# Row-normalised similarity from centred keys, and batch 0's queries and keys by groups of heads, in a two-layer attention and expert kernel

**Profile.** The page is one execution under the profiler, slowest core; times in us unless marked ns, Lnnn a source line. Parts: engine busy times, 40 slices in busy tenths (PEclk is TensorE's granted clock), DMA queues, the critical chain, the costliest instruction groups (busy, mean ns, idle before and its releaser), DMA issues.

```text
span 1391.3 us, 19232 instructions
## 1 busy us (share of the span) xinstructions
PE 1196.5 (86%) x6422; PEld 871.8 (63%) x6422; DVE 769.5 (55%) x1531; ACT 519.8 (37%) x1169; POOL 471.7 (34%) x525
## 2 busy tenths in 40 slices
PE   0798999887999987899998789998449999999990
PEld 0566777655877765677775567776336666666660
DVE  6574666578677768668866856654542222222220
ACT  1584322566422167542227644221222333333320
POOL 2520233640033463012446211121025555555530
PEclk9999999998999999999999899999759999999995
DMA  7002231000242100223300021642519999999947
GB/s 273 1 1 102 94 122 67 0 1 31 101 159 95 63 1 1 94 98 104 122 32 1 1 94 64 230 159 112 236 48 295 356 363 344 351 356 349 264 56 136
DMA packets 45745, 186.98 MB, mean 134 GB/s; under 512 B 6556, under 2 KB 9628, under 8 KB 31204
## 3 DMA queue, kind: packets, MB, share of 16 engines
q1 hardware_dynamic: 30804, 146.13, 27.6%
q0 software_dynamic: 14864, 39.85, 12.6%
HBM read 155.26 MB, written 34.90 MB: 137 GB/s over the span
## 4 chain that ended last, share of the span: by engine, by line
PE 68%; DVE 17%; ACT 4%; POOL 4%; issue 3%; DMA 2%; DVEq 0%; SPq 0%; POOLq 0%; ACTq 0%
PE PS L2148 13%; PE PS L1683 10%; PE PS L1685 9%; PE PS L1684 9%; PE PS L2164 4%; PE PS L1743 3%; PE PS L2168 3%; ACT P L801 2%; DVE NM L1227 2%; PE PS L2138 2%; PE PS L1762 2%; PE PS L1702 2%; DMA WRAW<-in_ffn 1%; POOL XN L644 1%; PE PS L1988 1%
## 5 line engine op out<-in xcount | busy, mean ns | idle before, releaser
L2148 PE MATMUL PS<-WE,XGT 128*128 128x384 f32 x512 | 195.2, 505 | 1.5 <-DVE HM L1660 0.8
L801 ACT ACTIVATE P<-PS,NM 128x512 f32<-128x512 f32 (+3 forms) x256 | 132.2, 535 | 51.0 <-DVE NM L1227 49.8
L672 POOL CAST HH<-HID 128x512 fp32r<-128x512 f32 x44 | 37.0, 841 | 330.9 <-DVE HID L1554 326.7
L1683 PE MATMUL PS<-XTH,WHI 128*128 128x512 f32 x352 | 141.1, 401 | 2.8 <-DVE WLO L1497 2.8
L925 ACT ACTIVATE WHI<-WRAW 128x1280 fp32r<-128x1280 f32 x44 | 56.1, 1274 | 220.4 <-DMA WRAW<-in_ffn 220.4
L1685 PE MATMUL PS<-XTH,WLO 128*128 128x512 f32 x352 | 138.1, 392 | 0.0
L1684 PE MATMUL PS<-XTL,WHI 128*128 128x512 f32 x352 | 137.9, 392 | 0.0
L1227 DVE TENSOR_REDUCE NM<-PS 128x2 f32<-128x1024 f32 (+2 forms) x96 | 98.6, 1041 | 47.0 <-PE PS L1692 46.5
L2148 PEld LDWEIGHTS PS<-WE,XGT 128*128 128x128 f32 x512 | 88.2, 192 | 57.9 <-issue 23.5
L1743 PE MATMUL PS<-ident,P 128*128 128x128 f32 x640 | 99.8, 294 | 22.7 <-ACT P L801 12.8
L1667 DVE COPY HMT<-PS 128x256 f32<-128x256 f32 x64 | 27.1, 424 | 163.9 <-PE PS L2157 163.9
(11 more groups left out here) (286 smaller groups left out, 2727.5 us busy)
## 6 DMA issues: line engine op xcount, KB each, us to landing
WE<-in_we SPq DMA_DIRECT2D x64, 1152.0 KB, 8.0
WRAW<-in_ffn SPq DMA_DIRECT2D x44, 1060.0 KB, 4.9
acc<-HN SPq DMA_DIRECT2D x17, 256.0 KB, 6.6
XIN<-in_x SPq DMA_DIRECT2D x4, 1024.0 KB, 5.6
out<-X SPq DMA_DIRECT2D x4, 1024.0 KB, 4.5
out<-acc POOLq DMA_DIRECT2D x1, 4096.0 KB, 22.9
hx<-HN SPq DMA_DIRECT2D x3, 1152.0 KB, 4.5
CTX<-in_ctx SPq DMA_DIRECT2D x4, 256.0 KB, 2.9
```

What stands on the lines that cost most here:

```text
L801: act.activation(prob(t, n), PS[:, c0:c0 + (t + 1) * P], ACT.Exp, bias=NM[:, c:c + 1], accum_out=SSUM[:, c:c + 1]).then_inc(S["p_ready"], 1)
L1683: pe.matmul(dst, a[0], b_[0], start=first, stop=False, **kw)
L2148: mm = pe.matmul(bank(2 + s % 2, 0, 2 * F1), XGT[s % 2][:, k, :], WE[s][:, k * 2 * F1:(k + 1) * 2 * F1], start=(k == 0), stop=(k == KC - 1))
```

**Old kernel.**

| what | value |
|---|---|
| runs | 1395.74, 1395.26, 1390.02 us; median 1395.26 us |
| profiled execution | 1393.19 us, span 1391.3 us |
| TensorE (PE) matmul busy | 1196.5 us, 86% of the span |
| VectorE (DVE) busy | 769.5 us, 55% |
| ScalarE (ACT) busy | 519.8 us, 37% |
| GpSimd (POOL) busy | 471.7 us, 34% |
| chain that ended last | PE 68%, DVE 17%, ACT 4%, POOL 4% |
| experts, from about 1031 us | PE busy 315.34 of 321 us |

**Reference program.**

```python
# x (4, 512, 512), ctx_512 (4, 512, 128): four batches of 512 rows
x = x + _L0_xattn_ref(_layernorm(x), ctx_512, ctx_512, ...)   # 16 heads, rms norm, rotation, causal softmax, w_out
x = x + _L0_ffn_ref(_layernorm(x), ...)                       # gated FFN of width 1376 with low-rank experts
x = x + _L1_xattn_ref(_layernorm(x), ctx_512, L1_xattn_W_k, L1_xattn_b_k, gamma, beta)
x = x + _L1_ffn_ref(_layernorm(x), ...)                       # 64 experts, top 8 of them

def _L1_xattn_ref(p, k_v, W_k, b_k, ln_gamma, ln_beta):
    kv = k_v @ W_k.T + b_k
    out = jnp.einsum('bij,bjd->bid', p, kv)
    sim = jnp.einsum('bid,bjd->bij', out, kv) * 512 ** (-0.5)
    mu = jnp.mean(sim, axis=-1, keepdims=True)
    var = jnp.var(sim, axis=-1, keepdims=True)
    sim = (sim - mu) * jax.lax.rsqrt(var + 1e-6) * ln_gamma + ln_beta
    return jax.nn.softmax(sim, axis=-1)
```

**Change tried.** Keys are centred (their mean over the 512 rows taken off), so a row of sim has mean zero, and its variance is the quadratic form of the row of o1 with the keys' covariance, COV. Rows are transposed without normalisation; their inverse deviation comes in later, in the scale of sim. The products of the FFN's last ranks move behind the first transposes of the next batch. In batch 0 queries are made by group of heads, the first with ScalarE's help, the others inside the attention; the splits of three weights move into that attention too, from VectorE to GpSimd.

```diff
+    RANKS = (3, 0, 1, 2)
# turning order of the ring beside a tail
             if tail and g == 1:
-                order += [("sim", 0, "a")]
+                order += [("var", "d")]
+            if tail and g == 2:
+                order += [("sim", 3, "d")]
...
             if tail and g == 1:
-                order += [("sim", 1, "a")]
+                order += [("vrow", "d")]
...
# GpSimd
-            for t in range(NT):
-                front_q(0, t, FIRST_QAB[t % len(FIRST_QAB)])
-            first_group(0)
...
+                pool.wait_ge(S["kv_ps"], 1 + b + 1)
+                pool.tensor_tensor(KVT[:, :], KVT[:, :], gam[:, :], ALU.mult).then_inc(S["gam_ready"], 1)
...
+            for i, (low, raw, high) in enumerate(((bdL, bd_raw, bdH), (acL, ac_raw, acH), (woL, wo_raw, woH))):
+                pool.wait_ge(setup_act, SPLITS + i + 1)
+                pool.tensor_tensor(low[whole], raw[whole], high[whole], ALU.subtract).then_inc(setup_pool, 1)
...
                 first_group(a)
-                power(b, 3)
-                normed(b, 3, XN, "xn3_ready")
                 pool.wait_ge(S["stack_T"], 1 + 5 * (a + 1))
                 stacks(a * G + 1, 1)
+                power(b, 3)
# ScalarE
+            def first_stacks():
+                act.wait_ge(S["f_dve"], FIRST["scaled"])
+                for t in range(NT):
+                    query_rows(t, 0, P)
+                act.activation(KS[...], KR[:, :, cols(0, HD)]..., ACT.Copy).then_inc(setup_act, 1)
+                for t in range(NT):
+                    query_rows(t, P, C)
+                act.wait_ge(S["q_ready"], 1 + 1)
+                for n in range(HPG):
+                    act.activation(qs[:, :, 0, :, :].bitcast(F32R), qin, ACT.Copy).then_inc(setup_act, 1)
...
-                act.activation(KVT[:, :], bank(0), ACT.Identity, bias=bk_col[:, 0:1]).then_inc(S["kv_act"], 1)
+                act.activation(KVT[:, :], bank(0), ACT.Identity, bias=bk_col[:, 0:1],
+                               accum_out=key_sum[:, :]).then_inc(S["kv_act"], 1)
+                act.activation(key_shift[:, :], key_sum[:, :], ACT.Copy, scale=-1.0 / T).then_inc(S["kv_act"], 1)
+                act.activation(KVT[:, :], KVT[:, :], ACT.Identity, bias=key_shift[:, 0:1]).then_inc(S["kv_act"], 1)
...
+                        act.activation(COV[:, :], bank(0, 0, P), ACT.Copy, scale=1.0 / T).then_inc(S["cov_sb"], 1)
# VectorE
-            for t in range(NT):
-                front_q(0, t, FIRST_QAB[t % len(FIRST_QAB)])
-            front_k(0)
+            front_scales(0, lambda: fstep(first_keys(0, HD, ...)))
+            first_query(0, 0)
+            low_keys()
+            first_query(0, 1)
+            for n in range(HPG):
+                low_query(n)
+            sig(first_keys(HD, CKV, (XW, QA, QB)), "k_ready", 1)
             dve.wait_ge(setup_loaded, SETUP_LOADED)
-            setup(dve.tensor_tensor(woL[:, :, :], wo_raw[:, :, :], woH[:, :, :], ALU.subtract))
...
+            def first_query(g, part):
+                sl = first_columns(g)
+                if part == 0:
+                    fstep(dve.tensor_tensor(first[0], X[:, :, sl], wq_bc[:, sl]..., ALU.mult))
+                    fstep.post(first_turned(first[1], 0, HD, cq, 0, HD))
+                else:
+                    fstep.post(first_turned(first[2], ROT, HD, sq, 0, ROT))
+                    fstep(first_turned(first[2], 0, ROT, sq, ROT, HD))
+                    sig(dve.tensor_tensor(QR[:, :, sl], first[1], first[2], ALU.add), "q_ready", g + 1)
...
+            def weighted(src, name, value):
+                sig(dve.tensor_tensor(Y[:, NT - 1, :], src, OT1[:, :], ALU.mult), name, value)
+            def similarity_variances(b, src, done):
+                inverse_root(b, 3)
+                done(dve.tensor_tensor(sm[3][:, :], src, sm[5][:, :], ALU.mult))
+                step(dve.tensor_tensor(sm[2][:, :], sm[3][:, :], sm[5][:, :], ALU.mult))
+                sig(dve.tensor_scalar(sm[0][:, :], sm[2][:, :], 0.0, EPS_SIM, ALU.max, ALU.add), "norm_in", NORMS * b + 4)
+            def similar(t, src):
+                return dve.scalar_tensor_tensor(out=Y[:, t, :], in0=src, scalar=sm[4][:, t:t + 1], in1=bet[:, :],
+                                                op0=ALU.mult, op1=ALU.add)
...
# VectorE, attention: x2 (residual) and its statistics, queries of batch 0
+                if tail:
+                    x2(b, 3)
                 maximum(0, 0)
+                if tail:
+                    x2(b, 0)
                 maximum(0, 1)
+                if tail:
+                    x2(b, 1)
+                    x2(b, 2)
                 for g in range(G):
+                    if g == 0:
+                        query_part(1, 0)
                     maximum(g, 2)
...
-                    if y:
-                        scaled[1] = scale_y(1, Y[:, 1, :])
...
+                    if sims:
+                        similarity_scales(b)
+                        y(0)
                     if g < G - 1:
                         stack(g + 1, 1, QST[0])
+                    query_part(g + 2, 0)
...
-                    if tail and g == 1:
-                        n = stats_y(2)
# TensorE, first group: ranks_out(b, t) is the FFN's three rank matmuls of tile t
+                stack(2)
+                stack(3)
+                    ranks_out(b, RANKS[0])
+                stack(4)
                 scores(fb * G, 0)
+                    ranks_out(b, RANKS[1])
                 scores(fb * G, 1)
+                    ranks_out(b, RANKS[2])
+                    ranks_out(b, RANKS[3])
...
+                def spread():
+                    pe.matmul(bank(turns.bank("var")), COV[:, :], OT1[:, :], ...)
+                def spread_rows():
+                    for t in range(NT):
+                        mm = pe.matmul(bank(bk, t, t + 1), Y[:, NT - 1, t * P:(t + 1) * P], one[:, :], ...)
+                def row_T(t):
+                    for k in range(KC):
+                        mm = pe.transpose(bank(bk, k * P, (k + 1) * P), X[:, t, k * P:(k + 1) * P], ident[:, :])
...
+                for k in range(KC):
+                    mm = pe.matmul(bank(0, 0, P), KV[:, k, :], KV[:, k, :], start=(k == 0), stop=(k == KC - 1))
+                mm.then_inc(S["cov_ps"], 1)
```

More of the change, by code:

```diff
@@ L177, in build @@
     sm = [sb(f"sm{i}", [P, NT]) for i in range(6)]
+    COV = sb("COV", [P, P])
+    one = sb("one", [P, 1])
+    key_sum, key_shift = sb("key_sum", [P, 1]), sb("key_shift", [P, 1])
     XN = sb("XN", [P, NT, C])
@@ L346, in build, with front_base, first_columns @@
     SETUP_LOADED = 16 * (len(CONSTANTS) + 4)
+    def front_base(fb):
+        return KSTEPS["f_dve"] * fb + KSTEPS["f_more"]
+    def first_columns(g):
+        return slice(g * P, (g + 1) * P)
+    QUERY_ROWS, KEYS_HIGH, SPLITS = 4, 5, 13
     DVE_G, POOL_G = KSTEPS["g_dve"], KSTEPS["g_pool"]
@@ L366, in build, with ranks_order @@
     FRONT_Q = (4, 5, 6, 8)
+    RANKS = (3, 0, 1, 2)
+    def ranks_order(b):
+        return range(NT) if b == B - 1 else RANKS
     def turning_order(tail):
@@ L382, in turning_order @@
             order += [("P", g, 2, 0, 1, "d"), ("P", g, 2, 1, 1, "a")]
-            if tail and g < 2:
-                order += [(("xT3", "sim")[g], 2, "a")]
+            if tail and g == 0:
+                order += [("xT3", 2, "a")]
+            if tail and g == 1:
+                order += [("sim", 0, "d")]
             if g < G - 1:
@@ L387, in turning_order @@
             order += [("P", g, 2, 2, 1, "d"), ("P", g, 2, 3, 1, "a")]
-            if tail and g < 2:
-                order += [(("xT3", "sim")[g], 3, "a")]
+            if tail and g == 0:
+                order += [("xT3", 3, "a")]
+            if tail and g == 1:
+                order += [("sim", 1, "d")]
             if tail and g == G - 1:
@@ L401, in turning_order @@
                 order += [("o1", "a")]
+            if tail and g == 1:
+                order += [("sim", 2, "d")]
         return order + [("inverse", G - 1, "o")]
@@ L630, in _ @@
             front_power(0, 2)
-            for t in range(NT):
-                front_q(0, t, FIRST_QAB[t % len(FIRST_QAB)])
-            first_group(0)
             def power(b, n, t0=0, t1=NT):
                 pool.wait_ge(S["norm_in"], 1 + NORMS * b + n)
[L637 to L645, removed]
+                dst = sm[5 if n == 3 else 1]
+                pool.tensor_tensor(dst[:, t0:t1], sm[0][:, t0:t1], mhalf[:, t0:t1], ALU.pow).then_inc(S["norm_out"], 1)
             def first_norm(a):
@@ L855, in attention @@
                         normed_T("xT3", 0)
+                    if tail and g == 2:
+                        exp_y(2)
                     exps(a, g, 3)
@@ L864, in attention @@
                         normed_T("xT3", 2)
-                    if tail and g == 1:
-                        similarity(2)
+                    if tail and g == 2:
+                        exp_y(3)
                     if g < G - 1:
@@ L874, in attention @@
```

(163 more changed lines are left out.)

277 lines of the change are left out of this document (155 added, 122 removed).

**After the run.** New time over old: 0.9707, so faster.

The changed kernel takes 1353.62 us in the median (1352.84 to 1355.74, four runs) against 1395.5 us for the kernel before (1390.02 to 1398.04, four runs): a ratio of 0.9707, with a 95% interval of 0.9677 to 0.9738. The profiled executions span 1351.7 and 1391.3 us.

What follows compares the result with a forecast made beforehand. Three stretches bound differently: TensorE idle at the start, VectorE pacing from 300 to 345 us in the middle batches, a serial last tail. 14 + 20 + 7 - 3 = 38 us off 1395.3 gives 1357 us, range 1344 to 1373.

Steps and rivals of the forecast that it cites:

- Start of batch 0: Before batch 0's first score reduction: fewer queries made first, shared with ScalarE; 19 us earlier, 5 us lost, net 14 us.
- the forecast's 28 us: Start of batch 0: predicted time of the first score reduction, near 28 us instead of 46.91 us.
- the 5: Attention of batch 0: 5 us counted lost, as some 10 us of VectorE query and key work returns there.
- Reordered rank products: Middle batches, three times: of TensorE's 2.60 us wait for the first probabilities, the reordering should win 2.3 us.
- the forecast's 20: Middle batches, three times: 6.8 us per batch from reordered rank products and VectorE's lighter load, in all 20 us.
- VectorE's passes in the last two groups: Middle batches, 300 to 345 us, paced by VectorE: eight 0.68 us similarity passes go, divisions start earlier; 4.5 us per batch.
- TensorE's extra work: Covariance, longer key chain and quadratic form: a cost to TensorE of about 3 us in all.
- Last tail: Serial tail of the last batch: statistics and scaling leave the chain, one variance chain runs beside the similarity matmuls; 7 us.

**Why the prediction was right, and where a step of it failed.**

The prediction was 1357 us, range 1344 to 1373, with 38 us to win; 1353.62 us and 41.9 us were measured. The sum was close because misses went both ways, and the measured gain itself depends on the clock of the runs that are compared: on one chip the kernel before took 1387.17 to 1389.93 us in three runs at a mean granted clock of 0.953 to 0.954 and 1395.57 to 1399.72 us in four at 0.941 to 0.943, which is 32 to 35 and 40 to 44 us above the changed kernel's 1355.30 us there. The two profiled executions, at 0.953 and 0.957, lie 39.7 us apart (1393.19 against 1353.49). The prediction counts from 1395.3 us and has no term for this; that its 38 us lies amid these figures is in part luck.

The largest single part of the gain is the start of batch 0: giving the old start back to the changed kernel costs 17.3 us (1372.56 against 1355.30 us on one chip). The rest is worth 23.0 us by the medians of that chip, 14.6 to 17.4 against the three runs of the kernel before at the higher clock. Its largest part lies in the third groups of heads of the three later attentions, 12.6 us by the traces, because VectorE paces them and has fewer passes to do.

- Start of batch 0, predicted net 14 us (19 earlier, 5 lost): 17 us. The first reduction came 19.8 us earlier (27.10 against 46.91 us), as forecast, though the forecast's 28 us was not added up from passes. Inside batch 0's attention 2.8 us of that was lost in the traces of the two kernels (lead 19.8 at the reduction, 17.0 at the last group). Against the changed kernel with the old start put back it was 4.4 us (19.9 and 15.5), close to the 5: in that execution TensorE's first group was 2.0 us shorter than in the kernel before, with the same instructions. With all queries made ahead of the reduction again, the kernel took 1363.62 us, 10.0 us more than the change's first median and 8.3 more than its second; in its trace the passes cost 10.7 us ahead of the attention and at least 3.4 inside, where VectorE had idle time. So the deferral gives some 7 to 10 of the 17 us. The other 7 to 10 us are what is left for the first group's lighter way: ScalarE's help, and GpSimd's adds and the weight splits off that path. No run separates these.
- Reordered rank products, predicted 2.3 us a batch: this step failed. The first probabilities did come 2.5 us earlier, counted from the FFN's last hidden product (6.97 against 9.47 us), but the first group then needed 1.9 us longer, since VectorE now makes the rows' statistics there, between the copies of probabilities that TensorE waits for: ahead of its first transposes of the similarity's rows TensorE waits 2.18 us for such a copy, and 0.40 us in the kernel before. With rank products and statistics put ahead again, the kernel took 1354.41 us, between the change's two medians (1353.62 and 1355.30), that wait was 0.40 us again, and batch 1 and 2 kept their first groups (24.51 and 24.49 us against 24.59 and 24.69). The wait was moved, not removed; the 2.3 us a batch, 6.9 of the forecast's 20, were not there.
- VectorE's passes in the last two groups, predicted 4.5 us a batch: 5.0 us in batch 1 (24.71 + 20.25 against 20.74 + 19.18), 4.9 in batch 2, and 6.8 in batch 3, where TensorE's granted clock before was 0.80 and 0.84 instead of 0.86 and 0.92. The mechanism held: four passes put back into the third group, 2.6 us of VectorE's time, made that group 2.1 to 3.1 us longer and the kernel 1362.09 us, 8.5 us above the change's first median and 6.8 above its second.
- TensorE's extra work, predicted 3 us in all: the second group grew by 1.4 us a batch, 4.3 in all. The quadratic form's two products and VectorE's small steps came into a group where TensorE was already busy 20.97 of 21.9 us; its busy time rose only to 21.66 of 23.4 us, so half of the growth is waiting, which the forecast of TensorE's work did not hold. That the small steps cause it was not tried. The covariance itself is 0.1 us of each stretch between attention and FFN (33.58 against 33.44 to 33.46 us).
- Last tail, predicted 7 us: the lead grew from 33.43 to 41.94 us, 8.5 us, up to the router's transposes; no run has the tail's part alone. Then 2.8 us went in this execution, mostly because the router's 32 products ran at a granted clock of 0.50 (1.2 GHz; 6.93 us) and in the kernel before at 0.91 (4.01 us). In another execution of the changed kernel they took 3.68 us, so that loss is no part of the change.

One part was not foreseen: the lead grew by 3.2 us between batch 0's attention and its FFN. The granted clock in that stretch was 0.90 before and 1.00 in the first trace of the change; in a second execution of the change it was 0.95 and the stretch 32.86 instead of 31.42 us. Four further kernels with the new start took 32.58 to 32.99 us there at 0.95 to 0.96, and the changed kernel with the old start put back 33.79 us at 0.93. So 1.2 to 1.6 us of the 3.2 is the clock of the first trace, and 0.8 to 2.0 us go with the new start; why is open. The 17.3 us of the start, by contrast, are a difference of medians on one chip.

The trace of the kernel before shows two costs in its start that the prediction did not name, in which VectorE and GpSimd slow each other:

```profile
16.52 0.75 DVE L1111 SCALAR_TENSOR_TENSOR XN<-XIN,FMV,wq_bc 128x512 f32<-128x512 f32 x1
...
19.14 1.86 DVE L1111 SCALAR_TENSOR_TENSOR XN<-XIN,FMV,wq_bc 128x512 f32<-128x512 f32 x1
19.18 1.27 POOL L593 TENSOR_TENSOR QR<-XN 128x512 f32<-128x512 f32 x1 [2.96 <-DVE XN L1108]
...
35.06 2.29 DVE L1150 TENSOR_TENSOR woL<-wo_raw,woH 128x2048 fp32r<-128x2048 f32 x1
35.19 2.42 POOL L602 CAST KS<-KR 128x256 fp32r<-128x256 f32 x1 [3.09 <-DVE KR L1130]
37.39 1.14 DVE L1151 TENSOR_TENSOR acL<-ac_raw,acH 128x864 fp32r<-128x864 f32 x1
37.79 1.31 POOL L604 TENSOR_TENSOR KS<-KR,KS 128x256 f32<-128x256 f32 x1 [0.18 <-POOL KS L602]
...
45.88 0.40 POOL L602 CAST KS<-KR 128x256 fp32r<-128x256 f32 x1 [1.34 <-PE PS L1713]
...
46.46 0.72 POOL L604 TENSOR_TENSOR KS<-KR,KS 128x256 f32<-128x256 f32 x1 [0.18 <-POOL KS L602]
```

GpSimd's adds cost VectorE directly: the same 128x512 pass took 0.75 us alone and 1.86 beside GpSimd's addition, and again 1.85 us in the next two tiles, 3.3 us in all. The Trainium skill, "GPSIMD Engine Reference", section 1, Specifications, says that GpSimd shares its SBUF interfaces with VectorE, with contention where a VectorE instruction has two SBUF inputs; the trace agrees, for the pass has two and takes 1.1 us longer. VectorE's weight splits cost GpSimd in turn: the cast and the subtraction of the stacked keys, for which TensorE waits until 39.24 us, took 2.42 and 1.31 us beside the splits of two weights, and 0.40 and 0.72 us for the next group of heads, 2.6 us less. Both costs are gone from the changed kernel's start, an estimated 6 of its 19.8 us by these rows.

**What to carry to other kernels.**

Work that must be done but not at once is cheaper inside a stage with idle time on its engine than ahead of the first result: here at least 3.4 us instead of 10.7, where VectorE was busy 35.93 of 47 us. Before counting a removed wait as won, look for the next thing in that engine's queue that the moved work now delays; 2.5 us won at one wait came back as 1.9 us in the copies behind it. Passes taken off an engine count one for one only in the group that it paces (2.6 us of passes gave 2.1 to 3.1 us there), and products added to a group in which TensorE was busy 20.97 of 21.9 us made it 1.4 us longer for 0.7 us of TensorE's time. Compare parts at like granted clocks before adding them up: the new start alone was worth 9.1 us by the medians, and 14 to 17 us between runs at like clocks.

**What the runs showed of the hardware.**

The kernel before has a spread of 12 us on one chip: three of seven runs at 1387.17 to 1389.93 us with a mean granted clock of 0.953 to 0.954, the others at 1395.57 to 1399.72 us with 0.941 to 0.943. With the start alone changed it is 6.7 us (1375.36 to 1382.08), while the kernel with the new similarity and the old start stayed within 1.1 us (1371.93 to 1373.02) in four runs at 0.955 to 0.957. What sets it was not tried.

TensorE's first work of a kernel also differs between executions of the same instructions. Eight transposes of probabilities in batch 0's first group, the kernel before, and then the kernel with only the old start kept:

```profile
50.71 1.92 PE L1743 MATMUL PS<-ident,P 128*128 128x128 f32 x8
53.30 1.92 PE L1743 MATMUL PS<-ident,P 128*128 128x128 f32 x8
```

```profile
50.38 1.05 PE L1814 MATMUL PS<-ident,P 128*128 128x128 f32 x8
51.75 1.17 PE L1814 MATMUL PS<-ident,P 128*128 128x128 f32 x8
```

The first transposes started at 39.24 and 39.32 us. The one execution still took 1.92 us for eight transposes 14 us later, the other 1.05 us after 11 us, and its first group was 2.0 us shorter (23.84 against 25.84 us). Eight such transposes took 1.92 us too where the profile shows a granted clock of 0.50 (1.2 GHz; with all queries made first, at 43.76 us) and 1.04 us at 1.00 (2.4 GHz; in the changed kernel, at 30.44 us). In both traces here the granted clock reads 1.00 from 50 to 53 us, so the level is read from the durations. The Trainium skill, "TensorE: Matmul & The Clock Gate", part 1, says that the number of slow matmuls at the start differs between runs of one kernel; these rows agree.
